# Two node passes of a graph transformer: biases folded ahead, orders changed, and the last pass turned back through a centring matrix

## What was changed

There are four parts. (1) `be2` of layer 0 is folded, once, into the biases `bq`, `bk`, `bv` and `bo` of layer 1, so the first node pass no longer adds it and stores `xo * g2` from DVE directly. (2) In the second edge pass `x1 + be2[1]` is computed once a group by DVE and stored to a new array `x1b`, with one load and one store of 256 KB for each group on the SP queue. (3) In the last pass PE turns back with a constant matrix of 256 columns in place of the identity of 128: the first half gives the centred rows times `g2`, the second the plain rows for the statistics. DVE then multiplies by 1/std and adds `x1b` in one instruction for each tile; the apply of N2 on ACT, the gain on DVE and both POOL additions go. (4) The orders of ACT and DVE in both node passes are new, and `residual1` runs one step earlier.

```diff
@@ join, k == 0, DVE
+ dve.tensor_scalar(be2m[:, :], ones[:, :], be2c[:, 0:1], None, ALU.mult).then_inc(s_wide, 1)
+ dve.tensor_scalar(centre[:, 0, :], ident[:, :], -1.0 / D, None, ALU.add).then_inc(s_centre, 1)
+ dve.tensor_copy(centre[:, 1, :], ident[:, :]).then_inc(s_centre, 1)
+ dve.tensor_tensor(centre[:, 0, :], centre[:, 0, :], g2[:, LAYERS - 1, :], ALU.mult).then_inc(s_centre, 1)
+ dve.tensor_tensor(bq[:, 1:2], bq[:, 1:2], banks[:, 4, 0:1], ALU.add).then_inc(s_folded, 1)
...
+ dve.tensor_tensor(bo[:, 1, :], bo[:, 1, :], be2[:, 0, :], ALU.add).then_inc(s_folded, 1)
@@ edges, l == 1: SP loads x1 and stores x1b; DVE, behind output(g - 1)
+ def shift(g):
+     P = g.P
+     dve.wait_ge(s_xl[g.u], (g.h + 1) * 16)
+     dve.tensor_tensor(xr[g.u][0:P, :, :], xr[g.u][0:P, :, :],
+                       be2[0:P, 1, :].unsqueeze(1).to_broadcast([P, T, D]), ALU.add).then_inc(s_xa, 1)
@@ nodes, POOL
- def gain(g):
-     if last_layer:
-         pool.tensor_tensor(xb[0:P, :, :], xs[g.u][0:P, :, :], be2[...], ALU.add).then_inc(s_xb, 1)
-     ...
-     pool.tensor_tensor(to[0:P, :, :], sg[0:P, :, :], add, ALU.add).then_inc(s_o, 1)
  def step(g):
      if near(g, 1):
          gather(near(g, 1))
-     if near(g, -4):
-         gain(near(g, -4))
@@ nodes, PE
  def back(g):
+     if last_layer:
+         for c in range(T):
+             last = pe.matmul(banks[0:P, PB + 2 * g.u + c // 2, (c % 2) * 256:(c % 2 + 1) * 256],
+                              y2T[:, c * P:(c + 1) * P], centre[:, :, :].rearrange("p k f -> p (k f)"),
+                              start=True, stop=True)
@@ nodes, ACT orders
  last layer:
- order = [(-2, norm1), (-6, norm3), (-2, scale), (-4, norm2), (-7, store), (-2, relu),
-          (-5, root3), (-1, root1), (-3, root2)]
+ order = [(-2, norm1), (-7, store), (-2, scale), (-1, root1), (-6, norm3), (-5, root3),
+          (-2, relu), (-3, root2)]
  first layer:
- order = [(-6, store), (-2, norm1), (-4, norm2), (-2, scale), (-1, root1), (-2, relu), (-3, root2)]
+ order = [(-2, norm1), (-1, root1), (-5, store), (-2, scale), (-4, norm2), (-2, relu), (-3, root2)]
@@ nodes, DVE
+ def residual3(g):
+     for c in range(T):
+         last = dve.scalar_tensor_tensor(out=res[g.u][0:P, c, :], in0=turned_back(g, 0)[:, c // 2, c % 2, :],
+                                         scalar=N2.rs[g.u][0:P, c, :], in1=xs[g.u][0:P, c, :],
+                                         op0=ALU.mult, op1=ALU.add)
  last layer:
- order = [(-2, rstd1), (-6, rstd3), (-4, rstd2), (-3, residual), (-5, stats3),
-          (-1, residual1), (-4, gain), (-3, stats2), (-1, stats1), (-5, meanvar3), (-1, meanvar1),
-          (-3, meanvar2), (2, places)]
+ order = [(-2, rstd1), (-5, residual3), (-1, stats1), (-6, rstd3), (-3, residual), (-1, meanvar1),
+          (2, places), (-5, stats3), (0, residual1), (-5, meanvar3), (-3, stats2), (-4, rstd2),
+          (-3, meanvar2)]
  first layer:
- order = [(-2, rstd1), (-4, rstd2), (-3, residual), (-1, residual1),
-          (-1, stats1), (-1, meanvar1), (-4, gain), (-3, stats2), (-3, meanvar2), (2, places)]
+ order = [(-1, meanvar1), (-4, rstd2), (-3, residual), (0, residual1), (0, stats1),
+          (-3, stats2), (2, places), (-3, meanvar2), (-1, rstd1), (-4, gain)]
```

More of the change, by code:

```diff
@@ L154, in program @@
         h1 = dram("h1", NODES, D)
+        x1b = dram("x1b", NODES, D)
         banks = ctx.enter_context(nc.psum_tensor("banks", [128, 8, 512], F32))
@@ L184, in program @@
         bv, bo, g2, be2 = (sb(n, [128, LAYERS, 128]) for n in ("bv", "bo", "g2", "be2"))
+        be2c, be2m = sb("be2c", [128, 1]), sb("be2m", [128, 128])
+        centre = sb("centre", [128, 2, 128])
         srcs, dsts, digit = (sb(n, [128, TILES], I32) for n in ("srcs", "dsts", "digit"))
@@ L326, in program @@
                       for l in range(LAYERS) for k in range(2)]
+            loads += [(be2c[:, :], a["ln2_b"][0, :].rearrange("(d a) -> d a", a=1))]
             loads += [(t[:, l, :], a[n][l, :].partition_broadcast(128)) for t, n in
@@ L857, in join @@
                 s_gat, s_scat = f_moved[k]
+                s_wide, s_fold, s_folded = sem("wide"), sem("fold"), sem("folded")
+                s_centre = sem("centre")
                 block = c2.enter_context(nc.Block())
@@ L891, in _ @@
                     if k == 0:
+                        dve.tensor_scalar(be2m[:, :], ones[:, :], be2c[:, 0:1], None, ALU.mult).then_inc(s_wide, 1)
+                        dve.tensor_scalar(centre[:, 0, :], ident[:, :], -1.0 / D, None, ALU.add).then_inc(s_centre, 1)
+                        dve.tensor_copy(centre[:, 1, :], ident[:, :]).then_inc(s_centre, 1)
+                        dve.wait_ge(s_centre, 1)
+                        dve.tensor_tensor(centre[:, 0, :], centre[:, 0, :], g2[:, LAYERS - 1, :], ALU.mult).then_inc(s_centre, 1)
+                        dve.wait_ge(s_fold, 3)
+                        dve.tensor_tensor(bq[:, 1:2], bq[:, 1:2], banks[:, 4, 0:1], ALU.add).then_inc(s_folded, 1)
+                        dve.tensor_tensor(bk[:, 1:2], bk[:, 1:2], banks[:, 5, 0:1], ALU.add).then_inc(s_folded, 1)
+                        dve.tensor_tensor(bv[:, 1, :], bv[:, 1, :], banks[:, 6, 0:128], ALU.add).then_inc(s_folded, 1)
+                        dve.tensor_tensor(bo[:, 1, :], bo[:, 1, :], be2[:, 0, :], ALU.add).then_inc(s_folded, 1)
                         dve.wait_ge(s_age, 32)
@@ L921, in _ @@
                 def _(pe):
+                    if k == 0:
+                        pe.matmul(banks[:, 4, 0:1], wq[:, 1, :], be2c[:, :], start=True, stop=True).then_inc(s_fold, 1)
+                        pe.matmul(banks[:, 5, 0:1], wk[:, 1, :], be2c[:, :], start=True, stop=True).then_inc(s_fold, 1)
+                        pe.wait_ge(s_wide, 1)
+                        pe.matmul(banks[:, 6, 0:128], be2m[:, :], wv[:, 1, :], start=True, stop=True).then_inc(s_fold, 1)
                     pe.wait_ge(s_uh, 1)
@@ L975, in norm_stats, with norm_meanvar @@
             last.then_inc(N.s_st, 1)
-        def norm_meanvar(dve, N, g):
+        def norm_meanvar(dve, N, g, used=None):
             P = g.P
@@ L980, in norm_meanvar @@
             if from_group(g, 2):
-                dve.wait_ge(N.s_out, g.n - 1)
+                dve.wait_ge(N.s_out if used is None else used, g.n - 1)
             carry_wait(dve, N.s_carry)
@@ L1267, in edges @@
                 s_att, s_atT, s_wo, s_out = sem("att"), sem("atT"), sem("wo"), sem("out")
+                s_xl, s_xa, s_xst = pair("x_loaded"), sem("x_added"), pair("x_stored")
+                xr = [own(f"xr{u}", [128, T, D]) for u in range(2)] if l == 1 else None
                 s_gat = a_gathered[l]
@@ L1285, in store, with load_x, store_x, step @@
                         sp.dma_start(sorted_rows(proj_rows, g), po[g.u][:, :, :]).then_inc(s_so[g.u], 16)
+                    def load_x(g):
+                        if from_group(g, 2):
+                            sp.wait_ge(s_xst[g.u], g.h * 16)
+                        sp.dma_start(xr[g.u][0:g.P, :, :], rows_of(x1, g, D).rearrange("p (c f) -> p c f", c=T))\
+                          .then_inc(s_xl[g.u], 16)
+                    def store_x(g):
+                        sp.wait_ge(s_xa, g.n + 1)
+                        sp.dma_start(rows_of(x1b, g, D), xr[g.u][0:g.P, :, :].rearrange("p c f -> p (c f)"))\
+                          .then_inc(s_xst[g.u], 16)
+                    def step(g):
+                        if l == 1:
+                            if near(g, 0):
+                                load_x(g)
+                            if near(g, -1):
+                                store_x(near(g, -1))
+                        if near(g, 0):
+                            store(g)
                     sp.dma_start(proj_rows[ZROW:ZROW + 128, :], bo[:, l, :]).then_inc(s_rest, 16)
-                    over_groups(sp, store)
+                    over_groups(sp, step, 1)
+                    if l == 1:
+                        for u in range(2):
+                            sp.wait_ge(s_xst[u], turns(u, 2) * 16)
                     for u in range(2):
@@ L1368, in step @@
                             output(near(g, -1))
+                            if l == 1:
+                                shift(near(g, -1))
+                    def shift(g):
[3 more added lines that the diff above has]
+                                          be2[0:P, 1, :].unsqueeze(1).to_broadcast([P, T, D]), ALU.add).then_inc(s_xa, 1)
                     def weigh(g):
@@ L1512, in nodes @@
                 r0, r1, y2T = (own(n, [128, 512]) for n in ("r0", "r1", "y2T"))
-                xo, sg, xb = (own(n, [128, T, D]) for n in ("xo", "sg", "xb"))
+                xo, sg = (own(n, [128, T, D]) for n in ("xo", "sg"))
                 res = [own(f"res{u}", [128, T, D]) for u in range(2)]
@@ L1522, in nodes, with turned_back @@
                 s_xt, s_h1T, s_w1, s_r0, s_r1 = sem("xt"), sem("h1T"), sem("w1"), sem("r0"), sem("r1")
```

(70 more changed lines are left out.)

## The computation

```python
x = _layernorm(x + _L0_gnn_ref(...))                 # x1: 50000 nodes x 128 features
h = x
for l in range(2):
    Q, K, V = h @ Wq + bq, h @ Wk + bk, h @ Wv + bv
    score = exp(clip(einsum(K[src], Q[dst]) / 4, -5, 5))
    wV, z = segment_sum(V[src] * score, dst), segment_sum(score, dst)
    h = _layer_norm(h + (wV / (z + 1e-6)) @ Wo + bo, g1, be1)
    h = _layer_norm(h + relu(h @ W1 + b1) @ W2 + b2, g2, be2)
x = _layernorm(x + h)                                # the output, float32
```

## Baseline

| | before |
|---|---|
| median of 3 runs | 5569.4 us (5557.16 to 5572.53) |
| the profiled execution: its own time, its span | 5555.88 us, 5554.2 us |
| PE, DVE, ACT, POOL busy over the span | 72%, 65%, 47%, 63% |
| granted PE clock, mean over the span | 0.862 |
| 2900 to 3400 us (first node pass): PE, DVE, ACT, POOL busy | 355.4, 414.8, 370.6, 342.8 us; clock 0.95 to 0.97 |
| 3400 to 4400 us (mostly second edge pass): PE, DVE, ACT, POOL busy | 754.30, 563.06, 250.71, 730.23 us; clock 0.88 |
| 4700 to 5400 us (last node pass): PE, DVE, ACT, POOL busy | 448.62, 438.39, 527.25, 451.31 us; clock 0.83 |

### Profiler output for the unedited kernel

The page is one execution under the profiler, slowest core; times in us unless marked ns, Lnnn a source line. Parts: engine busy times, 40 slices in busy tenths (PEclk is TensorE's granted clock), DMA queues, the critical chain, the costliest instruction groups (busy, mean ns, idle before and its releaser), DMA issues. The chain is left out here.

```text
span 5554.2 us, 86881 instructions
## 1 busy us (share of the span) xinstructions
PE 3973.5 (72%) x18851; PEld 2665.8 (48%) x18851; DVE 3604.6 (65%) x12419; ACT 2585.2 (47%) x6277; POOL 3478.8 (63%) x3574
## 2 busy tenths in 40 slices
PE   4588878866666777777677777677777766666665
PEld 2366757734344666666433333466666642222222
DVE  7888864468884555555488888455555547666666
ACT  2355534458882212222277777222222217777777
POOL 0077750067776777777566666677777756666665
PEclk9899985589998888888799999788988878888887
DMA  4344446656663333333333333233333333333333
GB/s 110 115 150 149 153 126 167 165 119 151 148 141 91 102 101 102 104 101 102 81 104 105 105 105 104 84 101 103 102 103 104 102 86 99 106 107 106 108 106 94
DMA packets 635825, 626.53 MB, mean 113 GB/s; under 512 B 116723, under 2 KB 472540, under 8 KB 635744
## 3 DMA queue, kind: packets, MB, share of 16 engines
q1 hardware_dynamic: 492426, 341.32, 21.6%
q0 software_dynamic: 101120, 207.49, 15.6%
q10 hardware_dynamic: 42198, 76.82, 3.8%
HBM read 363.35 MB, written 261.97 MB: 113 GB/s over the span
## 5 line engine op out<-in xcount | busy, mean ns | idle before, releaser
L1561 POOL DMA_INDIRECT n_ag<-proj_rows,n_node_at x784 | 750.5, 957 | 555.5 <-issue 284.5
L625 POOL DMA_INDIRECT edge_rows<-s_rows,s_place x392 | 380.5, 971 | 402.1 <-issue 397.2
L1614 PE MATMUL banks<-n_h1T,w 128*128 128x512 f32 (+1 forms) x784 | 512.6, 789 | 166.6 <-ACT n_h1T L1655 166.5
L1303 POOL DMA_INDIRECT a_hd<-x,a_ix x392 | 394.6, 1007 | 130.5 <-issue 125.0
L1303 POOL DMA_INDIRECT a_hd<-h,a_ix x392 | 391.7, 999 | 130.0 <-issue 121.5
L1086 POOL DMA_INDIRECT z_mg<-mean_rows,z_node_at x392 | 388.6, 991 | 130.9 <-issue 118.8
L1303 POOL DMA_INDIRECT a_hs<-x,a_ix x392 | 373.1, 952 | 143.1 <-issue 104.8
L1303 POOL DMA_INDIRECT a_hs<-h,a_ix x392 | 371.3, 947 | 125.7 <-issue 106.7
L1440 PE MATMUL banks<-ident,a_hs 128*128 128x128 f32 x784 | 160.6, 340 | 390.8 <-DMA a_hd<-x,a_ix 200.9
L1605 PE MATMUL banks<-ident,n_xh 128*128 128x128 f32 (+1 forms) x784 | 137.8, 302 | 411.9 <-ACT n_xh L1031 411.9
L1403 ACT ACTIVATE a_hsT<-banks 128x512 f32<-128x512 f32 x196 | 117.0, 597 | 643.4 <-PE banks L1440 643.4
(11 more groups left out here) (212 smaller groups left out, 10779.2 us busy)
## 6 DMA issues: line engine op xcount, KB each, us to landing
attn_rows<-a_ar SPq DMA_DIRECT2D x196, 272.0 KB
proj_rows<-a_po SPq DMA_DIRECT2D x196, 256.0 KB
m_rows<-edge_rows SPq DMA_DIRECT2D x98, 262.0 KB, 3.4
snap<-snapb SPq DMA_DIRECT2D x99, 256.0 KB
mean_rows<-m_mo SPq DMA_DIRECT2D x98, 258.0 KB, 3.3
s_past<-snap SPq DMA_DIRECT2D x98, 256.0 KB
s_rows<-in_edge_attr SPq DMA_DIRECT2D x97, 256.0 KB
z_xr<-in_x SPq DMA_DIRECT2D x97, 256.0 KB
```

Of the source, the lines that this page charges most:

```text
L625: pool.indirect_dma_start(edge_rows, bass.IndirectOffsetOnAxis(place[g.u][:, c:c + 1], 0), rows[g.u][:, c, :], None).then_inc(s_scat[g.u], 16)
L1303: pool.indirect_dma_start(to[g.u][:, c, :], None, table, bass.IndirectOffsetOnAxis(ix[g.u][:, c, k:k + 1], 0))\
L1561: pool.indirect_dma_start(ag[g.u][0:g.P, c, :], None, proj_rows, bass.IndirectOffsetOnAxis(at[g.u][0:g.P, c:c + 1], 0))\
L1614: pe.matmul(banks[:, bank, 0:W], w1[:, l, 128 * k:128 * (k + 1)], h1T[g.u][:, 0:W], start=True, stop=True).then_inc(s_w1, 1)
```

## Measured

The edit saved 7.2% of the run time.

The changed kernel takes 5168.3 us (median of 4 runs, 5157.6 to 5172.7) against 5566.5 us before: a ratio of 0.928, with a 95% interval of 0.926 to 0.930. The forecast said 5320 us, so the direction was right and the gain was 398 us in place of about 250, outside the range.

The account below looks back on a forecast made before the run. The prediction took a POOL-DVE ring to bound the last pass, with PE, DVE and ACT next. It summed 5569 - 170 (last pass) - 100 (first node pass) + 20 (second edge pass) to about 5320 us, between 5220 and 5430.

Parts of the forecast that it names:

- Set by a ring between POOL and DVE: Last node pass before, 9.86 us a group: POOL's gathers and two additions, statistics of N3, then DVE's next y.
- I add 1.6 to 2.2 us: Last node pass: PE's turn back with 1024 columns a group costs this much more than the transposes' 0.75 us.
- 8.1 us a group: Last node pass after the change: 1.75 us a group less, times 98, 170 us less.
- forecast 100 us shorter: First node pass: y's delay beside POOL's addition and that addition disappear, 7.45 to 6.4 us a group.
- forecast at +20 us: Second edge pass: POOL's gathers set the pace; 51 MB of traffic beside them may slow queues, costing 20 us.
- The way to the other side: PE stays at 0.83, last pass 9.9 us a group, first node pass no shorter, edge pass +50 us: 5620 us; slower 0.05.

## Afterwards

### Why the prediction was right on the side and wrong on the size

**The main cause.** Before, the last node pass ran at 9.62 us a group because two closed chains of nearly the same length held it, and the change opened both. One, of 9.8 us, ran through POOL: y, four gathers, two additions on POOL, the statistics of N3, y again. The other, of 9.2 us as read with POOL's additions gone, ran through ACT and DVE: the applies of N1, N3 and N2 on ACT, then gain, statistics and roots, then N1 again. With POOL's additions left out alone, the pass fell to 8.96 us a group (65 us in all); with ACT's apply of N2 left out alone, to 9.56 us (7 us); with both left out, to 7.81 us (178 us). The changed kernel with the orders of before takes 7.40 us, and this step goes with the granted clock (0.93 to 1.00); with its own orders it takes 6.95. These steps, 65, 113, 40 and 44 us, are the 262 us that the pass lost.

**"Set by a ring between POOL and DVE": right, and not enough.** The forecast had this ring set the last pass. DVE did wait 3.4 us a group for POOL's result. But making y one step earlier, which cuts that chain, left the pass at 9.60 us: DVE waited for ACT's apply instead. The forecast counted ACT by its busy time (7.4 us a group) and so did not see a chain of 9.2 us in which ACT and DVE take turns. That did the number no harm, because the change takes ACT's apply of N2 away too; this was luck.

**"I add 1.6 to 2.2 us" for PE, and 8.1 us a group: this step failed.** The forecast let PE set the pace of the last pass after the change, with its busy time of before (6.3 us a group) plus the wide turn back. Both were priced from rows at a mean granted clock of 0.83. After the change the pass was granted 1.00. The turn back measured 2.0 us a group, 1.2 more than the transposes, but the matmuls that multiply up fell from 2.9 to 1.9 us (592 ns a record; before, 1062 ns where the clock was at half and 593 ns where it was full), and PE as a whole, with more columns, is busy 6.2 us a group (516.5 over 83.25 groups) against 6.4 before (553.7 over 86.5). DVE is busy 6.5 us (539.1 over 83.25), and away from the ends a group came out at 7.10 us, not 8.1. With the turn back narrowed to 128 columns the pass as a whole went only from 6.95 to 6.69 us a group: PE is close to the limit and not 1.6 us or more above it. The forecast took 170 us off this pass and it lost 262. These 92 us are most of the 134 us by which the profile's gain of 384 us exceeds the forecast 250.

**The first node pass, forecast 100 us shorter, measured 134.** The reason was right: y, which mostly ran beside POOL's addition, took 1661 ns in the mean and takes 682 now. With the addition left out and the orders kept, the pass went from 7.40 to 6.71 us a group (67 us). With the addition kept and y merely made one step earlier, out of its way, it went to 6.93 (46 us), so y's delay looks like most of the 67 us. The granted clock of this pass rose as well (0.95 to 0.99 with the addition left out), and its share was not separated. The other 67 us are the orders, which the forecast did not price by themselves: the pass ended at 6.03 us, not at 6.4.

**The second edge pass, forecast at +20 us, measured +5.4.** POOL's gathers set its pace before and after (999 ns each, then 995), and DVE's extra addition and 51 MB of traffic fitted beside them. The first edge pass, where nothing was changed, moved by 6.2 us itself, so the 5.4 us are not shown to be a cost.

**The way to the other side, PE kept at 0.83 and the turn back falling between its matmuls,** did not come about: the clock did not stay, the new DVE order did shorten the first node pass, and the edge pass paid 5 us at most.

### What to carry to other kernels

Where two chains close at nearly the same length, taking work from one gives almost nothing and taking it from both gives much more than the sum; before pricing a change, remove the first wait on paper and follow what the engine would wait for next, adding durations across engines rather than the busy time of one. A pass in which no engine is busy for much more than 75% is where to look for such a chain. Price PE's work at both clocks: in this pass PE did more columns in less busy time, because the rest of its work got faster with the clock. And where DVE instructions with two inputs in SBUF and POOL's instructions can fall together, look at which ones a new order brings together: here an order that freed DVE lengthened POOL's gathers, as shown below.

### What the runs showed of the hardware

**DVE beside a POOL addition.** In the first node pass before, y, an addition on DVE with both inputs in SBUF, overlapped an addition on POOL of 1281 ns in 48 of 67 cases between 2900 and 3400 us. In each of them it ended 559 to 562 ns after POOL's had ended, whichever record began first, and took 2.05 us in the mean; the other 19 took 0.68 us. In the last pass y (674 ns) and the gain (685 ns) met no POOL addition; when y was made one step earlier there, the gain came to lie beside one and took 1491 ns. In the first pass the same edit took y out of the addition's way (721 ns) without hitting the gain (662 ns). The Trainium skill, in "SBUF — State Buffer", section "Who interferes with whom", says that a DVE instruction with two SBUF inputs contends with a GpSimd instruction that reads SBUF, and that the port pair that they share is an exclusive lock. The rows agree: DVE's instruction ends a fixed time behind POOL's.

**The granted clock.** The last pass was granted 0.83 with PE busy 65% of it before, 0.93 with POOL's additions and the apply left out (69%), and 1.00 in the changed kernel at either order (81 and 87%). In the records of before it went back and forth between the two levels, 1.2 and 2.4 GHz, all through the pass. The Trainium skill, in "TensorE: Matmul & The Clock Gate", section "What's actually happening", says that the clock is released by how busy PE has been; the runs agree in direction, and no threshold is read from them.

**POOL's gathers beside DVE.** In the first node pass after, a gather took 1147 ns of POOL's time in the mean, and 956 ns with the old orders. The timeline of the changed kernel shows two kinds:

```profile
3102.91 0.95 POOL L1625 DMA_INDIRECT n_ag<-proj_rows,n_node_at  x1 [0.30 <-issue]
3103.03 0.68 DVE L1766 TENSOR_TENSOR n_o<-n_xo,g 128x512 f32<-128x512 f32 x1
...
3109.05 0.69 DVE L1766 TENSOR_TENSOR n_o<-n_xo,g 128x512 f32<-128x512 f32 x1
3109.20 1.37 POOL L1625 DMA_INDIRECT n_ag<-proj_rows,n_node_at  x1 [0.30 <-issue]
...
3112.01 0.68 DVE L1787 TENSOR_TENSOR n_y<-n_ag,n_hr 128x512 f32<-128x512 f32 x1
3112.14 1.39 POOL L1625 DMA_INDIRECT n_ag<-proj_rows,n_node_at  x1 [0.30 <-issue]
```

In 177 of the pass's 392 gathers, y or the gain, both with two inputs in SBUF, was running on DVE when the gather began; each of these ended 823 to 845 ns after that instruction had ended. The other 215, with such an instruction beginning later (as at 3103.03) or none at all, took 955 ns in the mean and 994 at most. With the old orders 5 gathers of the pass began there. So the new orders cost POOL some 0.8 us a group in this pass. With four gathers and the gaps between them POOL needs 6.1 us a group, waits for no engine and sets the pace of 6.03. What the pass would gain with the gathers clear of both was not tried.
